# Layer 3 behind the next group's first turns, a fourth bank for the turns, and one weight split moved

**Profiler page.** How to read it: one execution, slowest core, us unless ns; L and a number is a source line. 1 busy time by engine, 2 the same in 40 slices (tenths; PEclk the granted TensorE clock), 3 DMA queues, 4 the chain that set the end, 5 groups by cost and what they waited for, 6 DMA issues and landing times.

```text
span 371.2 us, 10309 instructions
## 1 busy us (share of the span) xinstructions
PE 327.5 (88%) x4194; PEld 312.3 (84%) x4194; DVE 262.9 (71%) x745; ACT 147.2 (40%) x246; POOL 248.0 (67%) x260
## 2 busy tenths in 40 slices
PE   0776599999999999999999999999999999999265
PEld 0675589997999899997999899997999799998164
DVE  4889998958688667956796867956796868832012
ACT  2355553424515352535424352525343451536003
POOL 5877577777777777777777777777777777750000
PEclk9989999999999999999999999999999999999759
DMA  6999676472463436453556336443648236210400
GB/s 168 247 318 298 163 121 174 127 126 74 106 156 92 128 80 169 117 128 81 122 148 108 100 72 165 117 126 80 159 125 124 72 81 169 76 45 4 102 20 0
DMA packets 41559, 45.36 MB, mean 122 GB/s; under 512 B 21664, under 2 KB 34600, under 8 KB 41512
## 3 DMA queue, kind: packets, MB, share of 16 engines
q1 hardware_dynamic: 28021, 22.92, 26.2%
q0 software_dynamic: 8192, 16.79, 17.2%
q10 hardware_dynamic: 5299, 4.98, 4.7%
HBM read 38.47 MB, written 6.20 MB: 120 GB/s over the span
## 4 chain that ended last, share of the span: by engine, by line
PE 63%; DVE 18%; ACT 7%; DMA 6%; issue 4%; SPq 1%; ACTq 1%; DVEq 0%
PE bank_E L412 29%; PE bank_G L449 14%; DVE onehot L691 9%; PE bank_H L472 7%; PE bank_T L431 4%; DMA shared<-in_tbl 3%; PE bank_H L463 3%; ACT h1T_hi L626 2%; PE bank_H L431 2%; DVE table_lo L764 2%; PE bank_H L478 2%; ACT shared L621 2%; ACT ET L576 2%; DVE shared L733 2%; DMA squares<-shared 1%
## 5 line engine op out<-in xcount | busy, mean ns | idle before, releaser
L394 POOL DMA_INDIRECT E<-in_tbl,idx x256 | 247.8, 968 | 82.8 <-issue 77.2
L691 DVE TENSOR_SCALAR onehot<-rows,vid 128x256 fp32r<-128x256 int32 x640 | 200.7, 387 | 20.3 <-PE bank_E L412 15.9
L412 PE MATMUL bank_E<-onehot,table_hi 128*128 128x256 f32 x640 | 161.0, 290 | 20.8 <-DVE table_lo L764 20.8
L412 PE MATMUL bank_E<-onehot,table_lo 128*128 128x256 f32 x640 | 157.9, 286 | 0.0
L412 PEld LDWEIGHTS bank_E<-onehot,table_hi 128*128 128x128 f32 x640 | 124.4, 194 | 23.0 <-DVE table_lo L764 22.3
L412 PEld LDWEIGHTS bank_E<-onehot,table_lo 128*128 128x128 f32 x640 | 124.6, 195 | 0.0
L576 ACT ACTIVATE ET<-bank_E 128x512 f32<-128x512 f32 x40 | 32.7, 818 | 100.2 <-PE bank_E L412 97.2
L449 PEld LDWEIGHTS bank_G<-ET 128*54 128x54 f32 x2048 | 53.7, 130 | 5.7 <-issue 3.7
L449 PE MATMUL bank_G<-ET 128*54 128x54 f32 x2048 | 56.6, 214 | 1.9 <-DVE ET L698 1.6
L589 ACT ACTIVATE shared<-bank_G 119x432 f32<-119x432 f32 x64 | 34.0, 532 | 33.5 <-PE bank_G L449 31.6
L727 DVE TENSOR_TENSOR h1T_lo<-shared,h1T_hi 128x512 fp32r<-128x512 f32 x16 | 11.1, 697 | 37.9 <-ACT h1T_hi L626 37.9
(11 more groups left out here) (61 smaller groups left out, 284.1 us busy)
## 6 DMA issues: line engine op xcount, KB each, us to landing
rows<-in_rows SPq DMA_DIRECT2D x80, 128.0 KB, 4.5
shared<-in_tbl SPq DMA_DIRECT2D x10, 512.0 KB, 7.7
E<-in_tbl,idx POOLq DMA_INDIRECT x256, 2.6
squares<-shared ACTq DMA_DIRECT2D x16, 189.0 KB
squares<-shared SPq DMA_DIRECT2D x16, 189.0 KB
zT<-squares SPq DMA_DIRECT2D x62, 26.0 KB
dense<-in_dense SPq DMA_DIRECT2D x8, 128.0 KB
E<-in_w1p ACTq DMA_DIRECT2D x1, 768.0 KB, 7.3
```

Source lines behind the costliest of these rows:

```text
L394: pool.indirect_dma_start(out=E[:, tile % ETILES, table, :], out_offset=None, in_=gathered_tables[table], in_offset=bass.IndirectOffsetOnA ...
L412: last = nc.tensor.matmul(bank[bank_of(("PICK", g, unit))][:, half * GROUP:(half + 1) * GROUP], part[:, k, c * D:(c + 1) * D], onehot[:, n ...
L691: last = nc.vector.tensor_scalar(onehot[:, n % RING, c, :], rows_sb[n % ROWRING][:, :], vid[:, c:c + 1], None, op0=ALU.is_equal)
```

**Timings so far.**

- time, median of 3 runs: 373.58 us (373.11 to 373.7)
- the profiled execution's own time, and its span: 373.0 us, 371.2 us
- TensorE (PE) busy: 327.5 us, 88%
- VectorE (DVE) busy: 262.9 us, 71%
- GpSimd (POOL) busy: 248.0 us, 67%
- ScalarE (ACT) busy: 147.2 us, 40%
- granted TensorE clock, mean: 0.977

**Reference program.**

```python
e  = jnp.stack([tbl_f[ids[:, f]] for f in range(26)], axis=1)      # 2048 x 26 x 128
sd = jnp.einsum('bfd,bd->bf', e, dense)
ss = jnp.einsum('bfd,bgd->bfg', e, e)
z  = jnp.concatenate([dense, sd, ss[:, iu, ju]], axis=1)           # iu, ju: upper triangle
h  = jnp.concatenate([z, dense], axis=1)                           # 607 columns
h  = jnp.maximum(h @ W_top1 + b_top1, 0.0)                         # 512
h  = jnp.maximum(h @ W_top2 + b_top2, 0.0)                         # 256
y  = h @ W_top3                                                    # 1
```

**Modification.** Layer 3 of group g - 1 is run after the first two turn units of group g, and so is ScalarE's copy and store of its result; its bank is T1 where it was G1. The first tile's five turn units use the banks T0, T1, G0, G1, T0 where they used T0, T1, G0, T0, T1. In the prologue VectorE makes the first of the three low parts of w1 ahead of the last one-hot and the last table's low part, where it stood behind them.

```diff
     if kind == "T":
-        return (T0, T1, G0, T0, T1)[u] if u < NT else (H0, H1B, T0, T1, H0)[u - NT]
-    return {"G": (G0, G1) * (GUNITS // 2), "L1": (H0, H1B), "L2": (H0, G1), "L3": (G1,)}[kind][u]
+        return (T0, T1, G0, G1, T0)[u] if u < NT else (H0, H1B, T0, T1, H0)[u - NT]
+    return {"G": (G0, G1) * (GUNITS // 2), "L1": (H0, H1B), "L2": (H0, G1), "L3": (T1,)}[kind][u]
...
                 transpose_rows(g, (NT, NT + 1))
+                if g:
+                    layer3(g - 1, True)
                 gram(g, [0, 1])
...
                 if more:
                     pick(g + 1, 9)
-                layer3(g, more)
+                else:
+                    layer3(g, False)
...
                 copy_rows(g, [NT])
+                if g:
+                    store_y(g - 1)
                 copy_gram(g, [0, 1])
...
                 if more:
                     copy_picked(g + 1, 4)
-
+                else:
+                    store_y(g)
+
+            def store_y(g):
                 b = bank_of(("L3", g, 0))
                 wait_full(act, "L3", g, 0)
...
             for n in range(NX):
+                if n == NX - 1:
+
+                    dve.wait_ge(w1_hi_ready, 1)
+                    low_w1(0)
                 make_onehot(0, n)
...
-            dve.wait_ge(w1_hi_ready, 1)
-            low_w1(0)
             dve.wait_ge(w2_hi_ready, 1)
```

More of the change, by code:

```diff
@@ L121, in group_uses @@
     more = g + 1 < NGROUP
-    out = uses("T", [NT, NT + 1]) + uses("G", [0, 1]) + uses("T", [NT + 2]) + uses("G", [2, 3])
+    out = uses("T", [NT, NT + 1])
+    out += uses("L3", [0], g - 1) if g else []
+    out += uses("G", [0, 1]) + uses("T", [NT + 2]) + uses("G", [2, 3])
     out += uses("T", [NT + 3, NT + 4])
@@ L129, in group_uses @@
     out += uses("PICK", [4], g + 1) if more else []
-    return out + uses("L3", [0])
+    return out if more else out + uses("L3", [0])
 USES = [("PICK", 0, u) for u in range(NPU)] + [("T", 0, u) for u in range(NT)]
@@ L759, in _, with low_w1 @@
             dve.wait_ge(consts_loaded, 32)
+            def low_w1(c):
+                nc.vector.tensor_tensor(w1p_lo[:, c, :], w1p_raw[:, c, :], w1p_hi[:, c, :].bitcast(F32),
+                                        op=ALU.subtract).then_inc(w1_done, 1)
             for n in range(NX):
+                if n == NX - 1:
+                    dve.wait_ge(w1_hi_ready, 1)
+                    low_w1(0)
                 make_onehot(0, n)
@@ L765, in _ @@
                                         table_hi[:, n, :].bitcast(F32), op=ALU.subtract).then_inc(lo_ready, 1)
-            def low_w1(c):
-                nc.vector.tensor_tensor(w1p_lo[:, c, :], w1p_raw[:, c, :], w1p_hi[:, c, :].bitcast(F32),
-                                        op=ALU.subtract).then_inc(w1_done, 1)
-            dve.wait_ge(w1_hi_ready, 1)
-            low_w1(0)
             dve.wait_ge(w2_hi_ready, 1)
```

**Forecast.** TensorE was taken to bound the steady stretches. The sum was 373.6 - 5.2 (h2 waits) - 1.4 (T0 waits) + 0.6 (early low part of w1) = 367.6 us; the prediction was 367.7 us, range 366.4 to 370.0 us.

**After the run.** Run time went down by 2.4%.

The changed kernel takes 364.49 us (median of four runs, 363.74 to 365.84) against 373.35 us for the kernel before on the same chip: a ratio of 0.9764, with a 95% interval of 0.9737 to 0.9791. That is 8.9 us less, where 5.9 us less was forecast. The profiled execution took 363.74 us, with a span of 361.9 us (371.2 us before).

What follows compares the result with a forecast made beforehand.

Steps and rivals of the forecast that it cites:

- The turns: Fourth turn of a first tile waits for ScalarE to empty T0, seven times; bank G1 takes off 1.4 us.
- Layer 3 behind the turns: Six TensorE waits for h2 ahead of layer 3, covered by two turns with about 0.1 us to spare: 5.2 us less.
- The early low part of w1: In the prologue it delays TensorE's last lookup, so VectorE's next one-hots and turn copies come later: about 0.6 us more.
- No gather is waited for: GpSimd's gathers start earlier with the early low part, but TensorE waits for none, so no time was counted.
- The feared way to slower: Y copy delays ScalarE's first Gram copies; 1.3 us at seven boundaries, 9.1 us more; slower by over 0.2%: chance 0.06.

**Why the prediction was wrong.**

The direction was right and both waits went, but the time, 364.49 us, fell below the range of 366.4 to 370.0 us. The step that failed is the size given to two terms of the sum, 5.2 and 1.4 us: the idle time shown before an instruction was taken for what the stop costs. The stops cost 6.1 and 3.9 us.

- **The turns (forecast 1.4 us less).** This was seven times the shown 0.20 us. The stretch of 17 transposes fell from 2.35 us to about 1.80 us in six of the seven groups, 0.55 us each. With the fourth bank alone, and nothing else changed, the kernel went from 372.65 to 368.52 us, a ratio of 0.9875 (0.9851 to 0.9898). Three times the forecast, 4.1 us, came from this one line, and it is the larger part of the miss.
- **Layer 3 behind the turns (forecast 5.2 us less).** The turns cover the wait, as argued, but not with the 0.1 us to spare that was forecast: layer 3 still starts 0.06 us after VectorE has finished h2, and 0.04 to 0.12 us of each stop is left. The six stretches of the last pick lost 6.13 us, not 5.2 us, 1.02 us each where 0.87 us of idle time was shown; up to the Gram units behind layer 3 they lost 6.0 us. With layer 3 moved alone the kernel took 367.38 us against 372.65 us, a ratio of 0.984 (0.980 to 0.988); the interval holds both sizes, so that the 6.13 us rests on the traces. The gains of the two parts by themselves, 4.1 and 5.3 us, add up to 9.4 us.

The cause is seen at the matmuls. One lasts 0.28 us in the records and is followed by the next 0.12 us later. Before a wait the last one runs out alone, and idle time is counted only from its end; behind the wait the first ones also come more slowly (five transposes and the step to the next pick took 0.67 us, at 0.105 us each 0.53 us). The Trainium skill, "TensorE: Matmul & The Clock Gate", section "Step-by-step: what each phase is for", says that the drain of one matmul is hidden under the fill of the next only in a stream, and that a single one pays for it. The trace agrees: the stop that is shown as 0.85 us set the next start back by 1.01 us.

- **The early low part of w1 (forecast 0.6 us more).** The sign fits, and the size isn't clear of the noise. Alone in the old kernel it cost 0.7 us by the medians (ratio 1.0015, 0.9996 to 1.0033), with a gather wait of 3.28 us in the prologue of its trace; with one gather in 16 left out the changed kernel took 363.83 us with it and 362.99 us without (ratios 0.9725 to 0.9760 and 0.9692 to 0.9732). The delay goes the way that was said: TensorE waited 2.05 us ahead of the prologue's last lookup in the changed kernel's trace, 1.52 us before, and VectorE waited 0.65 us for w1d_hi.
- **"No gather is waited for" was wrong.** It was read at the old pace of 40.9 us a group. In the changed kernel's trace 214 steps from one gather to the next lie between 55.73 and 326.18 us, one every 1.26 us, 40.4 us for a group's 32, and TensorE now does a group in about 39.4 us. So the gathers' lead shrinks by 1 us a group. The changed kernel waits 0.32 us at 310 us, where the stretch of turns took 2.47 us in place of 1.80 us. It also waits 1.6 us in group 0. The kernels with one part of the change each waited there as well (2.0 us with layer 3 moved, 0.8 us with the fourth bank) or in the prologue (3.3 us with the early low part), so these waits aren't the work of the new pace alone, and their cause stays open. With the low part of w1 at its old place and all gathers the kernel took 367.96 us (364.68 to 370.06), with 5.0 us of gather waits in its trace; with one gather in 16 left out, 362.99 us. The changed kernel itself gained little by leaving it out (0.9764 to 0.9742, within the intervals). The forecast missed a second limit just behind the one it removed.
- **The feared way to slower**, the y copy ahead of ScalarE's Gram copies, would have cost 9.1 us. After the change the first four Gram units took the same 1.74 us a pair at six of seven boundaries, and 0.36 us longer at one, with no wait for a bank shown there.
- **Not foreseen:** the last layer 3 of the program now writes T1, which is free, and no longer waits for VectorE to empty the bank of layer 2's second half: 0.67 us of waits became 0.33 us. In the tail the granted clock also stood higher in this one profile; layer 1's first 24 matmuls took 4.74 us in place of 5.28 us. The other kernels of this study, whose layer 1 is the same, took from 4.59 to 5.29 us, so this isn't put down to the change.

The main cause of the 8.9 us is that thirteen short stops of TensorE are taken away, six of about 1.02 us and seven of about 0.55 us, some 10 us where their shown idle time was 6.6 us. In the trace the start up to the first turns is 0.5 us longer, a gather wait in the turns takes 0.7 us and two stretches of Gram units 0.6 us back, and the last group is 1.1 us shorter. What stays open is whether the early low part helps while all 16 gathers are there: with it the ratio to the kernel before was 0.9764 (0.9737 to 0.9791), without it 0.9853 (0.9784 to 0.9923), on different chips, and the traces with all gathers show no earlier gathers from it behind the prologue.

**What to carry to other kernels.**

Price a stop of TensorE, whose matmuls overlap, by the starts around it and not by its idle time: take the distance between the last start before and the first start after, and set against it the distance in an unbroken stretch. Of the two waits here the shorter was mis-sized the more (0.20 us shown, 0.55 us paid; 0.87 and 1.02 us), so a bank that ends a stop of 0.2 us is worth a look. When work is moved into a stop to cover it, size it against the full cost as well: 1.02 us of turns had only just room for a stop of 1.01 us. And when a change speeds up the engine at the limit, compare the new pace with every stream that was "not waited for" at the old one: here 40.4 us of gathers for a group stood just behind 40.9 us of matmuls, and ahead of 39.4 us.

**What the runs showed of the hardware.**

A single stop can cost twice. In the kernel with the low part of w1 at its old place TensorE stood idle for 2.33 us at 270.5 to 272.9 us, and 1.3 us after it resumed the matmuls went from one every 0.12 us to one every 0.21 us, until 277.5 us. The mean granted clock of 273 to 278.4 us is 0.68 of full speed, so that a part of the stretch ran at the lower of the two levels (1.2 and 2.4 GHz), and the two picks took 5.39 us in place of 3.90 us: 1.49 us more on top of the wait. A stop of 1.49 us in the group before was followed by no such fall. In the kernel with layer 3 moved alone one of 1.98 us, up to 54.58 us, was followed by a granted clock of 0.50, the lower level, from 55.3 to 58.7 us; in the changed kernel stops of 2.05 us, up to 44.74 us, and of 1.59 us, up to 54.44 us, left it at 1.00.

GpSimd's gather issues are not constant, and the traces show when one takes longer than the usual 0.94 us. One in the kernel with layer 3 moved alone, and a subtraction of VectorE that had begun before it (POOL's and DVE's timelines):

```profile
119.93 1.49 POOL L396 DMA_INDIRECT E<-in_tbl,idx  x1 [0.31 <-issue]
```

```profile
119.66 0.94 DVE L731 TENSOR_TENSOR zT_lo<-zT,zT_hi 128x768 fp32r<-128x768 f32 x1
```

The subtraction ends at 120.60 us and the gather issue at 121.42 us, 0.82 us later. From each kernel's 41st gather on, the eight traces hold 95 gather issues that start more than 0.02 us into a subtraction with two inputs. Of these 87 end 0.81 to 0.84 us behind the end of the subtraction, however long it still runs, and they take up to 1.54 us; of the 1601 others only three take more than 1.1 us. By these numbers an issue that starts inside such a subtraction gets on only when it has ended, and one that starts ahead of it or with it isn't slowed. The Trainium skill, "GPSIMD Engine Reference", section "Specifications", says that GpSimd shares its SBUF interface with VectorE and contends with instructions that have two SBUF inputs, as these have. The traces agree with that; no run changed it alone. A gather of 2.13 us in the kernel with the low part of w1 at its old place, at 214.8 us, overlapped only with one-hots, and stays unexplained.
